# Experts: where the down products of a 512-wide chunk stand among the steps of the 256-wide chunk that follows

### Which function is being tuned?

```python
# E = 8, cap = 1280, D = 128, D_FF = 512
buf = zeros((E, cap, D)).at[e_s, pos].set(xn[t_s], mode='drop')
gu = einsum('ecd,efd->ecf', buf, W12)
g, u = gu[..., :D_FF], gu[..., D_FF:]
h = silu(g) * u
y = einsum('ecf,edf->ecd', h, W3)
```

### What does the change do?

In the 256-wide chunk, the second step (j = 1) is no longer followed by a tile of down products. The third step (j = 2) is followed by tiles 0 and 1 of the 512-wide chunk before, and the fourth (j = 3) by tiles 2 and 3, as it was. In the 512-wide chunks nothing is altered.

```diff
                 if j and before:
                     tiles = CHUNKS[before[2]][1] // P
-                    down(*before, range(j - 1, j if j < NF - 1 else tiles))
+                    if c < NC - 1:
+                        down(*before, range(j - 1, j if j < NF - 1 else tiles))
+                    elif j >= 2:
+                        down(*before, range(2 * j - 4, 2 * j - 2))
```

### What did one profiled run look like?

One profiled execution on the slowest core, in us unless ns is written; L12 is line 12 of the kernel. 1 busy time (PEld: TensorE's weight loads), 2 busy tenths in 40 slices (PEclk: granted clock), 3 DMA queues, 4 the chain that ended last, 5 costly groups with the idle time before them and its releaser, 6 DMA issues. The chain is left out here.

```text
span 1107.4 us, 25286 instructions
## 1 busy us (share of the span) xinstructions
PE 934.8 (84%) x9152; PEld 701.2 (63%) x9152; DVE 823.1 (74%) x1905; ACT 682.9 (62%) x1320; POOL 495.2 (45%) x610
## 2 busy tenths in 40 slices
PE   4888999999999899995158998892499999999787
PEld 3577899888888888984035665562145555555455
DVE  4676688888888878776147767773589888987396
ACT  3576667676666666751046666662167777777586
POOL 4353444655555564654511010013777677750142
PEclk9799999999999999997579999997569999999999
DMA  8242233222222122201232332111111111110012
GB/s 188 53 106 53 72 80 80 55 53 55 55 48 58 41 60 48 63 12 45 60 91 81 118 104 76 53 30 38 52 50 54 48 50 48 46 42 18 1 22 56
DMA packets 104613, 65.39 MB, mean 59 GB/s; under 512 B 17715, under 2 KB 100116, under 8 KB 104496
## 3 DMA queue, kind: packets, MB, share of 16 engines
q1 hardware_dynamic: 88128, 45.46, 16.6%
q0 software_dynamic: 5760, 13.02, 4.1%
q10 hardware_dynamic: 10608, 5.37, 1.7%
HBM read 29.43 MB, written 18.87 MB: 44 GB/s over the span
## 5 line engine op out<-in xcount | busy, mean ns | idle before, releaser
L425 POOL TENSOR_TENSOR prob_l<-prob,prob_h 128x512 f16<-128x512 f32 x128 | 148.1, 1157 | 209.3 <-ACT prob_h L501 168.1
L1634 ACT ACTIVATE prob<-bank 128x512 f32<-128x512 f32 x256 | 148.4, 610 | 54.6 <-PE bank L1838 54.6
L1723 DVE TENSOR_REDUCE stat<-bank 128x2 f32<-128x512 f32 x256 | 164.1, 684 | 15.7 <-PE bank L1848 13.7
L498 ACT ACTIVATE prob<-bank,mask 128x512 f32<-128x512 f32 x128 | 88.1, 688 | 82.9 <-PE bank L896 79.5
L941 PE MATMUL bank<-u_out,o 128*128 128x128 f32 x1024 | 135.7, 276 | 0.0
L632 DVE TENSOR_TENSOR q<-bank,q 128x512 f16<-128x512 f32 x128 | 87.8, 688 | 60.7 <-ACT q L489 60.6
L941 PEld LDWEIGHTS bank<-u_out,o 128*128 128x128 f32 x1024 | 124.2, 192 | 1.3
L896 PE MATMUL bank<-q,xk 128*128 128x256 f16 x768 | 105.5, 274 | 5.6 <-DMA q<-m_neg 5.6
L1133 POOL DMA_DIRECT2D expert_out<-y x24 | 17.9, 745 | 180.2 <-ACT y L1200 180.2
L1266 DVE TENSOR_TENSOR hidden<-bank,gate 128x512 f32<-128x512 f32 (+1 forms) x96 | 56.3, 600 | 55.3 <-ACT gate L1183 55.1
L666 DVE TENSOR_TENSOR o<-bank,num 128x512 f32<-128x512 f32 x128 | 87.5, 683 | 8.7 <-PE bank L926 8.0
(11 more groups left out here) (231 smaller groups left out, 2522.9 us busy)
## 6 DMA issues: line engine op xcount, KB each, us to landing
comb<-xs SPq DMA_DIRECT2D x128, 64.0 KB, 2.1
comb<-rows SPq DMA_DIRECT2D x128, 64.0 KB, 2.3
slots<-zeros ACTq DMA_DIRECT2D x5, 1024.0 KB, 6.0
x_raw<-slots SPq DMA_DIRECT2D x7, 640.0 KB, 5.3
w_raw<-in_w SPq DMA_DIRECT2D x8, 512.0 KB, 3.5
expert_out<-y POOLq DMA_DIRECT2D x16, 256.0 KB, 3.3
rows<-xs SPq DMA_DIRECT2D x64, 32.0 KB
w_raw<-in_w SPq DMA_DIRECT2D x32, 64.0 KB, 3.4
```

The lines of the kernel that those rows point to most:

```text
L425: g.tensor_tensor(prob_l[:, u % 2, :], prob[:, u % 2, :], prob_h[:, u % 2, :], ALU.subtract).then_inc(low_ready, 1)
L498: s.activation(prob[:, u % 2, :], scores[u % 2][:, :], ACT.Exp, bias=mask[:, u:u + 1], scale=SM0)
L1634: s.activation(prob[:, h % (2 * PG1), :], scores[n % 3][:, :], ACT.Exp, scale=SM1).then_inc(prob_ready, 1)
L1723: d.tensor_reduce(stat[:, j % 2, h % PG1, h // PG1, :], bank_of("max", j, h)[:, :].rearrange("p (t k) -> p t k", t=2), AX.X, ALU.max).then ...
```

### What were the times without the change?

| | before |
|---|---|
| time, median of 3 runs | 1113.38 us (1111.77 to 1115.08) |
| the profiled execution: its time, its span | 1109.05 us, 1107.4 us |
| busy TensorE | 934.8 us (84%) |
| busy VectorE | 823.1 us (74%) |
| busy ScalarE | 682.9 us (62%) |
| mean granted TensorE clock | 0.938 |

### Faster or slower?

New time over old: 1.0036, so close to no change.

The change made the kernel a little slower: 1114.83 us (median of 22 runs, 1110.41 to 1122.37) against 1111.37 us of the kernel before (22 runs, 1105.8 to 1119.29), a ratio of 1.0036 with a 95% interval of 1.002 to 1.0051. That is about 4.0 us more, 2.2 to 5.7; the two medians themselves are 3.5 us apart, 0.31%, which lies inside that interval. The first three runs of the kernel before, 1113.38 us in the median, lay 2 us above what more runs gave. The profiled execution after took 1115.08 us, with a span of 1113.5.

A forecast was written before the change was run, and what follows sets the result against it. The prediction took TensorE to set the pace in the experts' stretch, busy 21.3 of 24.0 us. Its wait grows by 0.33 us in each of 8 experts: 1113.4 + 2.6 = 1116.0 us, between 1113.7 and 1118.0.

The forecast's parts named there:

- Where TensorE restarts: 256-wide chunk, behind the second step: TensorE starts again at 656.59, after the first 256-wide hidden product, 0.33 us later than before.
- The work that is left is the same: TensorE after its restart: the change adds no work, removes none, and no instruction's duration moves.
- Nothing gives it back: Third step: its gate product is ready some 0.35 us earlier, but ScalarE takes it only at 658.26, behind the x part.
- The shift goes through: At the next chunk the other engines wait for TensorE, so the later restart, 0.33 us, is passed on.
- The sum, 8 times 0.33 = 2.6 us: Experts' stretch: 8 experts, each 0.33 us longer, make the kernel 2.6 us slower.
- The whole time: Whole kernel: 1113.4 + 2.6 = 1116.0 us, slower by 0.24%.
- Within 0.3%: Whole kernel: the time changes by no more than 0.3% either way; chance 0.70.
- The two other ways: Whole kernel: clearly slower at 1118.6 us, or faster at 1111.8 us; chances beyond 0.3% were 0.25 and 0.05.
- The slower one: TensorE's restart: VectorE pushed back too, or restart only after the second product, 0.65 us eight times, 1118.6 us; chance 0.25.
- The faster one: Third step: earlier product shortens ScalarE's backlog by 0.2 us an expert more than the wait grows, 1111.8 us; chance 0.05.

### Why was the prediction right on the mechanism, and a little low on the time?

The main cause of the measured outcome, 4.0 us more of which the experts account for 2.88: in the 256-wide chunk TensorE has nothing that it can start behind its second step, in the order before as in the order after. Before the change it waited there 0.97 us for the last low half of the 512-wide chunk; after it, 1.31 us for the first 256-wide hidden product, because VectorE makes that product right behind that low half and it ends 0.33 to 0.34 us later. Moving the down products didn't fill the wait; it hung it on a later instruction of the same queue. An expert went from 24.18 to 24.52 us. When VectorE was made to give out the hidden product first and ScalarE its gate earlier, and nothing of the change was undone, the wait fell to 0.71 us and the expert to 23.92.

Point by point:

- *Where TensorE restarts.* Forecast: 0.33 us later than before, from the product's end at 656.12 plus 0.42 and a lag of 0.05. Measured: 0.34, with the product's end and TensorE's start again 0.05 apart. That this is the cause, and not a neighbour of it, is shown by making VectorE's first 256-wide hidden product ahead of the last 512-wide low half instead of behind it: on the changed kernel this swap shortened an expert by 0.26 us, on the kernel before it lengthened it by 0.68. The Trainium skill, "TensorE: Matmul & The Clock Gate", Part 3, "The mechanism", says that matmuls start and end in strict program order. By that rule a matmul that is ready can't pass one that waits, and the trace agrees: with the swap on the kernel before, the hidden product that the third step needs was ready at 655.93, and TensorE still stood until 656.59 for the low half that its down matmuls, ahead of that step, were waiting for.
- *The work that is left is the same.* Held, over the whole kernel: TensorE is busy 935.0 us, after 934.8.
- *Nothing gives it back.* Held: the third step's products came earlier, but ScalarE took them only behind the x part that it owes VectorE, 2.74 us behind the low half's start before and after. The new grouping of the down products, two tiles and two, took nothing either: with one tile and three, the fourth step starts 0.68 us nearer to the restart, and an expert stayed at 24.52 us.
- *The shift goes through.* Held, in full: 0.34 us of wait, 0.34 us of expert. The next chunk gives none of it back: TensorE's next wait, for a hidden product in the next expert's 512-wide chunks, ends 11.88 us after the restart and lasts 0.76 us in both kernels.
- *The sum, 8 times 0.33 = 2.6 us.* Too small by one term. In the last expert VectorE has no weights or x of a next expert to prepare, its low half comes early, and TensorE had waited for it only 0.15 us; there the wait grew by 0.50, to 0.65, since the hidden product came later behind the low half, 0.76 us from start to start instead of 0.60. The sum is 7 times 0.34 plus 0.50, which is 2.88 us, and the stretch grew by 2.88. The forecast took one expert's row for all eight. The restart in the last expert, timeline of the kernel before:

```profile
749.28 0.23 PE L1350 MATMUL bank<-w,h 128*128 128x128 f16 x1 [0.15 <-DVE h L1256]
```

And of the kernel after:

```profile
756.57 0.28 PE L1328 MATMUL bank<-xT,w 128*128 128x256 f16 x1 [0.65 <-DVE hidden L1266]
```

- *The whole time.* The forecast was 1116.0 us and 0.24% more; 1114.83 us and 0.36% more were measured. The closeness of the microseconds owes something to chance, since the kernel before turned out 2 us quicker than its first three runs. In the ratio the forecast was 0.12% low. 2.88 us would be a ratio of 1.0026, which is inside the interval; whether the other 1.1 us are real is open. "Within 0.3%" got the largest chance, 0.70, and the middle of the measurement lies just outside; with an interval from 0.20 to 0.51% the side isn't settled.
- *The two other ways.* The slower one, a restart only behind the second hidden product, 0.65 us later than before, didn't happen: TensorE went on 0.34 us later, while VectorE made the second. The faster one, a gain from ScalarE's shorter backlog, didn't either: the third gate started where it had, 2.74 us behind the low half's start.

What stays open is the work outside this stretch of the experts. The span less the stretch was 932.0 us before and 935.2 after. In the other four kernels it was 933.4 (changed, VectorE's order swapped), 929.8 (before, swapped), 938.5 (changed, one tile and three) and 937.4 (changed, swapped, ScalarE's gate earlier). It scatters over 8.7 us, three times the effect, and it is the second largest for the kernel that the timings call the fastest. Most of the scatter lies ahead of the first instruction that any of these edits moves: the first of ScalarE's copies of w3 starts at 580.75 before, 585.16 after, and 580.27, 578.38, 587.34 and 586.01 in the other four, 9.0 us from first to last, while from the last store to the end the six kernels differ by some 3 us. So it isn't the moved work that scatters there, and single spans say nothing about a change of this size. Whether the edits do anything behind the last store is below what one profile can show.

### What carries over to other kernels?

To move work out of a wait, ask what the engine meets next instead: if that is made by the same queue behind the thing waited for, the wait grows by the distance between the ends of the two, here 0.34 us, and 0.50 in the last expert. Look at the producer's order first. Here the gain was to be had by letting VectorE and ScalarE deliver what TensorE asks for next, ahead of what it asks for later.

For effects of some tenths of a per cent, measure the period of the loop by an instruction that comes once in each turn. It came out at 24.52 us in both kernels whose restart was the same, and it told 24.26 from 24.52 us, where the timed ratios were 1.0035 and 1.0036.

### What did the runs show of the hardware?

- One engine's handover to the next was steady: VectorE's recorded end to TensorE's start was 0.05 to 0.06 us at this restart in all six kernels, whether TensorE waited for the low half or for the hidden product. Such a restart could be forecast to some hundredths of a microsecond from the producer's start and duration alone.
- Neighbouring VectorE instructions overlap in the records. The 512-wide low half of 0.69 us at 655.52 in the kernel before was followed by the next instruction 0.60 us after its start, at 656.12, and the 256-wide product of 0.42 us at 655.61, in the changed kernel with VectorE's order swapped, by the next at 655.95, 0.34 after it. So what an instruction costs the queue is its distance, and what it costs the one who waits for it is its duration. The Trainium skill, "VectorE: DVE Perf Modes", "The TRN2 errata", gives (N + 151) / 0.96 ns for an f32 `tensor_tensor` add, and 691 ns as measured for 512 columns; for 256 columns the formula makes 424 ns, an estimate. Here 0.69 us was recorded for the 512-wide subtraction into f16 and 0.42 for the 256-wide product from a bank, neither of them an f32 add, and both agree with it.
